# Rows of the six q·k products in the score stacks: 6 partitions apart in place of next to each other

## The diff under test

The 96 rows of the products stay partitions 12 to 107 of both stacks. Product n had rows 12+16n to 12+16n+15; it now has rows 12+n, 18+n, ..., 102+n. Both stacks are permuted alike.

```diff
 R_QK = 12
-R_MAX = R_QK + 6 * HD
+NPROD = 6
+R_MAX = R_QK + NPROD * HD
...
+def qk_rows(n):
+    return slice(R_QK + n, R_QK + NPROD * HD, NPROD)
...
                 for n in products:
-                    rows = slice(R_QK + HD * n, R_QK + HD * n + HD)
+                    rows = qk_rows(n)
                     qv = q_parts[Q_PARTS[n], group, b0:b1].rearrange("b h d t -> d (b h) t")
                     kv = k_parts[K_PARTS[n]].rearrange("(h d) t -> d h t", d=HD)
                     sp.dma_start(q_stack[rows, par, b0:b1, :, :]..., qv)
                     sp.dma_start(k_stack[rows, par, :, b0 * TB:b1 * TB], kv[:, hs, b0 * TB:b1 * TB])
```

## The program it belongs to

```python
# layer 0                                  # layer 1
scores = einsum('bhtd,bhsd->bhts',q,k)*D**-0.5      scores = q@k^T/sqrt(D), -inf above the diagonal
probs = softmax(scores + causal)                    scores += -slope[h]*|t-s|;  probs = softmax(scores)
x = x + (probs@v) @ Wo + bo                         x = x + (probs@v) @ Wo.T + bo
x = x + grouped_ffn(layernorm(x))                   x = x + (top2_experts + shared_ffn)(layernorm(x))
```

## Where the time went without the edit

| | |
|---|---|
| time, median of 3 (lowest to highest) | 1507.64 us (1507.2 to 1513.88) |
| the profiled execution: span | 1506.2 us |
| busy share: PE, DVE, ACT, POOL | 91%, 67%, 45%, 11% |
| share of the 16 DMA engines' span (q1) | 23.1% |

### Profiler output for the unedited kernel

The page is one execution under the profiler, slowest core; times in us unless marked ns, Lnnn a source line. Parts: engine busy times, 40 slices in busy tenths (PEclk is TensorE's granted clock), DMA queues, the critical chain, the costliest instruction groups (busy, mean ns, idle before and its releaser), DMA issues.

```text
span 1506.2 us, 20133 instructions
## 1 busy us (share of the span) xinstructions
PE 1374.2 (91%) x7816; PEld 624.4 (41%) x7816; DVE 1014.5 (67%) x2035; ACT 683.9 (45%) x853; POOL 171.6 (11%) x231
## 2 busy tenths in 40 slices
PE   3757999999999998999985899999999999899998
PEld 2432333333333343665543333333333334365565
DVE  7666988988988814445375798898898881424221
ACT  2403446665666664212250344566666566523211
POOL 5510030011010000000041003001101000100000
PEclk9987999999999998999998799999999999899999
DMA  4595200800800000000059620080080000000000
GB/s 129 165 122 62 58 14 1 98 8 5 97 5 5 8 5 4 29 1 1 0 152 132 67 75 5 1 94 12 2 101 5 5 8 5 5 0 15 15 14 14
DMA packets 55487, 58.10 MB, mean 39 GB/s; under 512 B 13110, under 2 KB 49886, under 8 KB 55344
## 3 DMA queue, kind: packets, MB, share of 16 engines
q1 hardware_dynamic: 55392, 56.81, 23.1%
HBM read 37.02 MB, written 15.18 MB: 35 GB/s over the span
## 4 chain that ended last, share of the span: by engine, by line
PE 77%; DVE 12%; DMA 6%; ACT 2%; SPq 1%; issue 1%; POOL 1%; DVEq 0%; ACTq 0%; POOLq 0%
PE psum L889 17%; PE psum L857 15%; PE psum L872 15%; PE psum L982 8%; PE psum L960 6%; DVE mx L1132 5%; PE psum L968 5%; DMA k_stack<-k_parts 2%; PE psum L907 2%; PE psum L875 2%; PE psum L860 2%; DMA q_stack<-area 2%; PE psum L920 1%; PE psum L812 1%; DVE area L1149 1%
## 5 line engine op out<-in xcount | busy, mean ns | idle before, releaser
L732 ACT ACTIVATE work<-psum 128x1024 f32<-128x1024 f32 (+3 forms) x640 | 542.0, 893 | 457.2 <-PE psum L872 249.5
L1132 DVE TENSOR_REDUCE mx<-psum 128x1 f32<-128x512 f32 (+3 forms) x1120 | 679.3, 668 | 96.4 <-PE psum L857 56.7
L857 PE MATMUL psum<-k_stack,q_stack 108*128 108x512 bf16 (+3 forms) x1280 | 394.9, 364 | 35.2 <-DMA k_stack<-k_parts 24.9
L872 PE MATMUL psum<-q_stack,k_stack 111*128 111x512 bf16 (+3 forms) x1280 | 347.5, 353 | 14.3 <-DMA q_stack<-area 12.8
L889 PE MATMUL psum<-work,v_stage 128*32 128x512 f32 (+3 forms) x2560 | 300.3, 541 | 6.9 <-DVE area L1149 6.0
L857 PEld LDWEIGHTS psum<-k_stack,q_stack 108*128 108x128 bf16 x1280 | 116.1, 99 | 315.7 <-DVE mx L1132 234.2
L872 PEld LDWEIGHTS psum<-q_stack,k_stack 111*128 111x128 bf16 x1280 | 118.1, 99 | 159.6 <-ACT work L732 61.6
L982 PE MATMUL psum<-w_mix,work 128*128 128x256 f32 x512 | 123.2, 400 | 0.9 <-DVE work L1275 0.9
L1171 DVE TENSOR_TENSOR xs<-psum,xs 128x512 f32<-128x512 f32 x32 | 22.1, 691 | 134.1 <-PE psum L982 85.7
L982 PEld LDWEIGHTS psum<-w_mix,work 128*128 128x128 f32 x512 | 101.0, 201 | 21.3 <-issue 5.8
L860 PE MATMUL psum<-tri,ident_bf 128*128 128x128 bf16 x512 | 102.9, 227 | 0.0
(11 more groups left out here) (120 smaller groups left out, 866.9 us busy)
## 6 DMA issues: line engine op xcount, KB each, us to landing
q_stack<-q_parts SPq DMA_DIRECT2D x36, 256.0 KB
k_stack<-k_parts SPq DMA_DIRECT2D x36, 256.0 KB
q_parts<-work SPq DMA_DIRECT2D x32, 192.0 KB, 2.8
k_parts<-work SPq DMA_DIRECT2D x16, 384.0 KB, 3.0
xT<-area SPq DMA_DIRECT2D x32, 128.0 KB, 2.6
q_stack<-q_parts SPq DMA_DIRECT2D x12, 192.0 KB, 10.7
k_stack<-k_parts SPq DMA_DIRECT2D x12, 192.0 KB, 11.8
xs<-x SPq DMA_DIRECT2D x4, 512.0 KB, 5.5
```

The costliest lines, as they stand in the source:

```text
L732: act.activation(probs[:, (2 * k + hh) % 4, :, 0:w], psum[:, 2 * hh:2 * hh + 2, 0:w], ACT.Exp).then_inc(at_exp[l], 1)
L857: last = pe.matmul(dst, q_stack[0:KA, par, i // TPB, h0 + h, i % TPB * P:(i % TPB + 1) * P], k_stack[0:KA, par, h0 + h, s0:s0 + w], start= ...
L872: last = pe.matmul(psum[:, h, 0:w], k_stack[0:KB, grp % 2, h, j * P:(j + 1) * P], q_stack[0:KB, grp % 2, b, h, TB - w:TB], start=True, sto ...
L1132: V.tensor_reduce(mx[:, h0:h0 + nh, i, s0 // TB], slot[:, 0:nh * w].rearrange("p (h c) -> p h c", h=nh), AX.X, ALU.max).then_inc(a_max[l], 1)
```

## A guess before measuring

PE was taken to bound the kernel over the whole span; 29 us from its two waits for stack loads and stored maxima plus 3 us for the matrix clock gave 1507.6 - 32 = 1475 us, 8 in 10 between 1459 and 1495.

## On the chip

The edit saved 2.4% of the run time.

The kernel took 1474.59 us with the rows 6 apart (median of 4, 1470.63 to 1482.35) against 1510.76 us (median of 4) of the kernel before on the same chip. The ratio is 0.9764, 95% interval 0.9735 to 0.9793: some 36 us faster. The profiled execution took 1470.63 us, with a span of 1468.6 us against 1506.2.

A forecast was written before the change was run, and what follows sets the result against it.

The forecast's parts named there:

- The target partitions hold the loads, not DRAM reads or the 1 KB pieces.: Stack loads: 16 adjacent partitions probably hold 104 GB/s; rival, 1 KB pieces or DRAM, about 1507 us, within 0.5% 0.10.
- At an estimated 165 GB/s the backlog shrinks by 8 us per layer and takes 16 us of the wait for group 0's parts.: Group 0 loads in each layer: the 22.8 us backlog shrinks by 8 us, taking 16 of PE's 24.9 us wait.
- The stack of group 1 ends before the maxima are stored, and nearly all of the 12.8 us goes.: Store of maxima behind group 1's 3 MB stack: faster loading takes nearly all of PE's 12.8 us wait.
- Both waits together, 29 us.: PE's waits for group 0's parts and for the stored maxima, twice each: together 29 us less.
- 3 us for the matrix clock, which would fall less in a stretch with fewer idle gaps.: PE's matrix clock in the stretch with fewer idle gaps: expected to fall less, adding 3 us of gain.
- Nothing given back by VectorE.: VectorE's reductions could return some of the gain; nothing was taken off for it.
- Later stacks load under other work and do not matter.: Stack loads later in the kernel: they run under other work and count for nothing.

## Afterwards

### Why the prediction was right

The forecast was 1475 us (1459 to 1495), and 1474.59 us were measured. The main cause: with 16 adjacent target partitions the loads of the q and k stacks moved at only about 104 GB/s (2.36 MB in 22.8 us in layer 0), and PE stood still for the backlog at the start of each layer. Rows 6 apart cut the landing time of a 192 KB transfer from 11.8 to 5.0 us, and PE's waits for these transfers and for a store queued behind them from 37.7 to 7.7 us. That the time was met to half a microsecond is luck: the forecast took 32 us off 1507.6 us, and the measured gain was 36 us from a median before of 1510.76.

- *The target partitions hold the loads, not DRAM reads or the 1 KB pieces.* Right, and shown. The same 55,392 packets and 56.81 MB took 15.7% of the DMA engines' span in place of 23.1%, and with nothing changed but the step between rows a transfer landed in 11.8 us (adjacent), 4.9 us (2 apart), 8.9 us (3 apart) and 5.0 us (6 apart). Spreading as such is not the cause, or 3 would beat 2. What fits all four is how many of the 16 rows fall on the fullest set of eight partitions, four aligned ones and the four that lie 32 further (4, 2, 3 and 2 rows); that 1 and 3 are also the odd steps was not separated from it. The kernels took 1477.69 us with rows 2 apart and 1486.09 us with rows 3 apart. The Trainium skill (SBUF — State Buffer, section on the DMA port swizzle) puts just those eight partitions on one port, and the traces agree: counted by aligned fours alone, rows 3 apart and 2 apart have at most two each, yet they landed in 8.9 and 4.9 us. It also says that the number of ports reached sets the bandwidth, and there the measurement differs: by its table rows 3 apart reach 8 or 9 ports and rows 2 apart reach 8, yet 3 apart was slower (8.9 against 4.9 us), and rows 6 apart reach 13 or 14 and landed no faster (5.0 us).
- *At an estimated 165 GB/s the backlog shrinks by 8 us per layer and takes 16 us of the wait for group 0's parts.* Right in size. In layer 0 the backlog took 13.7 us in place of 22.8 (issued from 81.26 us, landed at 94.94), which is 172 GB/s, and the wait fell by 17.2 us, from 24.9 to 7.7. The 165 was a guess: the one row behind it, a weight load at 144 GB/s, shows that more than 104 is possible and not how much.
- *The stack of group 1 ends before the maxima are stored, and nearly all of the 12.8 us goes.* Right: that wait vanished. It did so with fast loads for groups 1 to 3 alone (1494.37 us), and it grew to 21.5 us with a fast group 0 alone (1498.67 us), so it belongs to the stack loads behind group 0, of which only group 1's stands ahead of the store in the queue.
- *Both waits together, 29 us.* Measured: 30.0 us less waiting.
- *3 us for the matrix clock, which would fall less in a stretch with fewer idle gaps.* The size is not settled. In the profiled pair PE was busy 9.3 us less (1364.9 after 1374.2), and the granted clock from 104 to 139 us was 1.00 in place of 0.74; but with rows 2 apart, at the same waits, PE was busy 1378.0 us and the clock of that stretch was 0.80. The other three kernels lay between, at 1369.6 to 1370.8 us. A small gain is likely all the same: the mean granted clock of whole executions was 0.945 to 0.958 in nine of the kernel before, 0.957 to 0.968 in four with rows 6 apart and 0.956 to 0.965 in four with rows 2 apart. Beside the fall of PE's idle time (28.3 us with rows 6 apart, 32.5 with rows 2 apart, one profile each) about 8 us of the 36 and under 1 us of the 33 that the medians gained are left for it.
- *Nothing given back by VectorE.* Not contradicted: PE's wait for its reductions rose from 9.3 to 11.0 us, but it was 8.0 us with rows 2 apart, so the rise is not tied to the change.
- *Later stacks load under other work and do not matter.* PE waited for no transfer of a stack other than those two per layer, before or after. That the stacks of groups 2 and 3 are worth nothing was not tried by itself.

### What to carry to other kernels

Where a transfer has only 16 rows, put the rows on different sets of partitions: count the rows per aligned four, adding those 32 partitions away, and make the largest count small; a permutation that both operands of a matmul share cost the matmul nothing here (mean 361 ns after 364 in the first pass). A small store that stands behind a bulk load on the same queue can wait for all of it (16.2 us to land behind the slow stack of group 1, 1.7 us in the median), so a faster load pays once more at the store, and making only the first load fast moves part of the wait there. Check the layout by landing time per transfer in the trace: it told rows 3 apart from rows 2 apart at a glance (8.9 against 4.9 us).

### What the runs showed of the hardware beyond that

Issuing a transfer to stepped partitions takes the SyncE queue longer. Each line gives issue ns as lowest/median/highest; before, then after:

```profile
L500 SPq DMA_DIRECT2D k_stack<-k_parts x60: 426/448/4092, 65.0 to 1102.2; - x60
```

```profile
L507 SPq DMA_DIRECT2D k_stack<-k_parts x60: 595/609/708, 65.3 to 1063.3; - x60
```

It is 609 ns in place of 448 (median), and the same 609 ns with rows 2 and with rows 3 apart. The long issues of before (up to 4092 ns for k and 4706 for q, probably the queue held back by the transfers ahead) shrank to at most 708 and 1630 ns. Twelve issues, from 81.26 to 88.93 us, are now more than half of the 13.7 us that the backlog of group 0 takes, so the queue's issue time, and no longer the landing alone, may be part of the 7.7 us of waiting that is left; no run separates the two.
